# The order of one slot on TensorE, VectorE and ScalarE in a six-layer windowed-attention transformer

## What was changed

The order inside a slot is changed on three engines, and two small pieces of work change engine.

- VectorE: q's sum of the unit before and the rotation of this unit stand right behind the scores' minimum (and the feed-forward's statistics), ahead of residual and gating; the sum of squares and its floor come after those. The rotation now waits for ScalarE's squares. The floor (128x8) is moved from GpSimd to here.
- ScalarE: in a slot with gelus the squares are taken ahead of the first two gelus, and the attention outputs of that slot are kept by VectorE, through the `keep_o` it already has. `square` has two buffers.
- TensorE: output projection, the feed-forward's third up part, v projection, the token transposes and the first up part are done behind the transposes of q and k, and then the scores and the attention outputs.

```diff
-        square = sb("square", [P, 2 * QH, DH])
+        square = sb("square", [P, 2, 2 * QH, DH])
...
         def scalar_keeps_o(n):
-            return n <= UNITS
+            return n <= UNITS and chunk(n, 3) is None
...
# VectorE
-                    dve.tensor_reduce(sumsq[:, r, 0, :], square[:], AX.X, ALU.add).then_inc(ssq_done, 1)
+                    dve.tensor_reduce(sumsq[:, r, 0, :], square[:, u % 2], AX.X, ALU.add).then_inc(ssq_done, 1)
+            def rotate(u):
+                l, t, j = parts(u)
+                r = u % ROT_RING
+                dve.wait_ge(square_done, u + 1)
+                if t == 0:
+                    dve.wait_ge(tables_set, (l + 1) * TILES)
+                tab = tables[:, l % 2, t]
+                heads = QK_PS[:].rearrange("p (s h d) -> p s h d", s=2, h=QH)
+                for side in range(2):
+                    last = dve.tensor_tensor(rot[:, r, :, side * QH:(side + 1) * QH, :],
+                                             heads[:, side, None, :, :].broadcast_to([P, 2, QH, DH]),
+                                             tab[:, side, :, None, :].broadcast_to([P, 2, QH, DH]), ALU.mult)
+                last.then_inc(rot_done, 1)
+            def sum_q(u):
+                q_cos, q_sin = (halves(u, part, 0) for part in range(2))
+                dve.wait_ge(rot_done, u + 1)
+                dve.tensor_tensor(q_cos, q_cos, q_sin[:, :, ::-1, :], ALU.add).then_inc(qsum_done, 1)
+            def floor_sums(u):
+                r = u % ROT_RING
+                dve.wait_ge(ssq_done, u + 1)
+                dve.tensor_scalar(sumsq[:, r, 1, :], sumsq[:, r, 0, :], 1e-24, None, ALU.max).then_inc(floor_done, 1)
...
                 if result(n, "stats") == 0:
                     result_stats(0)
+                if (u := unit(n, K_LAG)) is not None:
+                    sum_q(u)
+                if n < UNITS:
+                    rotate(n)
                 if (f := chunk(n, 4)) is not None:
-                    if squares_first(n):
-                        sum_squares(n)
                     residual(f)
                     invert_sums(n)
...
                     gated(f, 1)
-                if not squares_first(n):
+                if n < UNITS:
                     sum_squares(n)
-                if (u := unit(n, K_LAG)) is not None:
-
-                    q_cos, q_sin = (halves(u, part, 0) for part in range(2))
-                    dve.wait_ge(rot_done, u + 1)
-                    dve.tensor_tensor(q_cos, q_cos, q_sin[:, :, ::-1, :], ALU.add).then_inc(qsum_done, 1)
-                if (u := unit(n, 0)) is not None:
-                    l, t, j = parts(u)
-                    r = u % ROT_RING
...
-                    last.then_inc(rot_done, 1)
+                    floor_sums(n)
...
# GpSimd
-                    pool.wait_ge(ssq_done, u + 1)
-                    pool.tensor_scalar(sumsq[:, r, 1, :], sumsq[:, r, 0, :], 1e-24, None, ALU.max).then_inc(floor_done, 1)
...
# ScalarE
                     act.wait_ge(proj_done, u + 1)
-                    act.activation(square[:].rearrange("p h d -> p (h d)"), QK_PS[:], ACT.Square).then_inc(square_done, 1)
+                    wait(act, ssq_done, u - 1)
+                    act.activation(square[:, u % 2].rearrange("p h d -> p (h d)"), QK_PS[:], ACT.Square).then_inc(square_done, 1)
...
                 if not squares_first(n):
                     keep_o(n)
+                    take_squares(n)
                 if (f := chunk(n, 3)) is not None:
                     gelu(f, 0)
                     gelu(f, 1)
-                if not squares_first(n):
-                    take_squares(n)
...
# TensorE
                     last.then_inc(qkT_done, 1)
-                if (u := unit(n, S_LAG)) is not None:
...
-                    last.then_inc(s_done, 1)
-                if n < UNITS and (f := chunk(n, 3)) is not None:
-                    up(f, 2)
-                if (u := unit(n, V_LAG)) is not None:
...
-                    project(VP_PS[:, 0:QC], l, t, j, slice(2, 3)).then_inc(v_done, 1)
                 if (u := unit(n, Y_LAG)) is not None:
...
                     if j == QUADS - 1:
                         last.then_inc(y_done, 1)
+                if n < UNITS and (f := chunk(n, 3)) is not None:
+                    up(f, 2)
+                if (u := unit(n, V_LAG)) is not None:
+                    l, t, j = parts(u)
+
+                    wait(pe, pT_kept, through(n, PT_LAG))
+                    if n <= PT_LAG:
+                        wait(pe, v_kept, u)
+                    project(VP_PS[:, 0:QC], l, t, j, slice(2, 3)).then_inc(v_done, 1)
+                if (f := chunk(n, 0)) is not None:
+                    to_tokens(f)
+                if (f := chunk(n, 2)) is not None:
+                    up(f, 0)
+                if (u := unit(n, S_LAG)) is not None:
+                    l, t, j = parts(u)
+                    if n <= O_LAG:
+                        pe.wait_ge(qk_kept, u + 1)
+
+                    wait(pe, min_done, u)
+                    for c in range(QH // 2):
+                        for side, g in TURNS:
+                            rows = slice(64 * side, 64 * side + 64)
+                            keys = t * P + g * GQ
+                            last = pe.matmul(S_PS[side][g * GQ:(g + 1) * GQ, c * GK:(c + 1) * GK],
+                                             qk_sb[rows, j, c, WIN + keys:WIN + keys + GQ],
+                                             qk_sb[rows, j, 2 + c, keys:keys + GK], start=True, stop=True)
+                    last.then_inc(s_done, 1)
                 if (u := unit(n, O_LAG)) is not None:
...
                     last.then_inc(o_done, 1)
                 if n >= UNITS and (f := chunk(n, 3)) is not None:
                     up(f, 2)
-                if (f := chunk(n, 0)) is not None:
-                    to_tokens(f)
...
-                if (f := chunk(n, 2)) is not None:
-                    up(f, 0)
```

More of the change, by code:

```diff
@@ L986, in _ @@
                     last.then_inc(qkT_done, 1)
+                if (u := unit(n, Y_LAG)) is not None:
+                    l, t, j = parts(u)
+                    if unit(n, QT_LAG) is None:
+                        pe.wait_ge(o_kept, u + 1)
+                    if j == 0:
+                        pe.wait_ge(attn_in[l % 2], (l // 2 + 1) * NATTN * 16)
+                        wait(pe, y_written, u // QUADS)
+                    for c in range(2):
+                        last = pe.matmul(Y_PS[:, 0:P], wo[:, l % 2, 2 * j + c, :], oT[:, u % O_RING, c * P:c * P + P],
+                                         start=(j == 0 and c == 0), stop=(j == QUADS - 1 and c == 1))
+                    if j == QUADS - 1:
+                        last.then_inc(y_done, 1)
+                if n < UNITS and (f := chunk(n, 3)) is not None:
[10 more added lines that the diff above has]
+                    up(f, 0)
                 if (u := unit(n, S_LAG)) is not None:
```

## The computation

```python
def attn_layer(x, Wqkv, qs, ksc, Wo):
    q, k, v = heads(x @ Wqkv)
    q = l2norm(q) * qs                      # t / max(norm(t), 1e-12)
    k = l2norm(k) * ksc
    q = q * cos * scale + rotate_half(q) * sin * scale
    k = k * cos / scale + rotate_half(k) * sin / scale
    out = local_attention(q, k, v)          # own window of 32 keys and the one before, banded softmax
    return out.reshape(b, n, INNER) @ Wo

def ffn_layer(x, g, bln, W1, b1, W2, b2):
    xn = layernorm(x) * g + bln
    a, gate = split(xn @ W1 + b1)
    return a * gelu(gate) @ W2 + b2

for i in range(6):
    x = attn_layer(shift_tokens(x), ...) + x
    x = ffn_layer(shift_tokens(x), ...) + x
```

## The kernel as it stood

| | |
|---|---|
| time, median of 2 runs | 640.16 us (638.23 to 642.08) |
| time of the profiled execution | 639.5 us |
| its span (the page) | 637.4 us |
| PE busy | 596.9 us (94%) |
| PEld busy | 444.7 us (70%) |
| DVE busy | 510.8 us (80%) |
| ACT busy | 508.0 us (80%) |
| POOL busy | 506.6 us (79%) |
| chain that ended last, by engine | PE 78%, DVE 7%, ACT 4%, SPq 4% |

### Profiler output for the unedited kernel

How to read it: one execution, slowest core, us unless ns; L and a number is a source line. 1 busy time by engine, 2 the same in 40 slices (tenths; PEclk the granted TensorE clock), 3 DMA queues, 4 the chain that set the end, 5 groups by cost and what they waited for, 6 DMA issues and landing times.

```text
span 637.4 us, 18120 instructions; the slowest of 8 cores (633.8 to 637.6 us)
## 1 busy us (share of the span) xinstructions
PE 596.9 (94%) x6240; PEld 444.7 (70%) x6240; DVE 510.8 (80%) x1954; ACT 508.0 (80%) x1685; POOL 506.6 (79%) x642
## 2 busy tenths in 40 slices
PE   6747989999999999999999999999999999999984
PEld 5514767777777777777767777777777777777763
DVE  3377779888899788899888889788888898888745
ACT  1315878988998989988979988989988889988851
POOL 1038989799889898889798889798989797989611
PEclk9859999999999999999999999999999999999985
DMA  6711231351211251211251211341211211211100
GB/s 167 185 48 38 52 84 44 71 150 45 69 54 51 70 147 45 77 39 52 72 147 41 77 45 46 93 130 38 82 46 44 73 45 39 52 39 52 38 13 21
DMA packets 60238, 43.33 MB, mean 68 GB/s; under 512 B 16118, under 2 KB 59252, under 8 KB 60148
## 3 DMA queue, kind: packets, MB, share of 16 engines
q1 hardware_dynamic: 60148, 42.18, 25.0%
HBM read 18.23 MB, written 0.33 MB: 29 GB/s over the span
## 4 chain that ended last, share of the span: by engine, by line
PE 78%; DVE 7%; ACT 4%; SPq 4%; DMA 3%; issue 2%; POOL 1%; POOLq 0%; ACTq 0%
PE bank L882 28%; PE bank L1032 10%; PE bank L997 8%; PE bank L1018 7%; PE bank L970 7%; PE bank L983 7%; PE bank L911 7%; PE bank L933 2%; DVE rot_memory L612 2%; DMA scales<-in_k_scale 2%; ACT probs L813 2%; DMA vs_memory<-raw_memory 1%; ACT square L767 1%; SPq L319 1%; DVE sumsq L547 1%
## 5 line engine op out<-in xcount | busy, mean ns | idle before, releaser
L882 PE MATMUL bank<-wqkv,X 128*128 128x512 f32 x480 | 217.4, 535 | 14.8 <-DVE rot_memory L612 11.3
L677 POOL TENSOR_TENSOR rnorm<-sumsq,half_neg 128x8 f32<-128x8 f32 x120 | 204.7, 1706 | 0.0
L813 ACT ACTIVATE probs<-scores,rowmin 128x96 f32<-128x96 f32 x480 | 173.5, 370 | 0.4 <-DVE rowmin L569 0.2
L612 DVE TENSOR_TENSOR rot_memory<-bank,tables 128x512 f32<-128x512 f32 x240 | 153.7, 681 | 0.9
L653 POOL TENSOR_TENSOR probs<-probs,rsum 128x384 f32<-128x384 f32 x120 | 101.0, 841 | 48.9 <-DVE rsum L552 46.8
L767 ACT ACTIVATE square<-bank 128x512 f32<-128x512 f32 x120 | 71.7, 598 | 66.9 <-PE bank L882 66.7
L569 DVE CUSTOM_DVE_ANT_0 scores<-bank,masks,rnorm 128x96 f32<-128x96 f32 x480 | 120.4, 305 | 1.6 <-PE bank L997 1.6
L547 DVE TENSOR_REDUCE sumsq<-square 128x8 f32<-128x512 f32 x120 | 82.1, 684 | 41.7 <-ACT square L767 39.9
L882 PEld LDWEIGHTS bank<-wqkv,X 128*128 128x128 f32 x480 | 74.4, 191 | 41.2 <-issue 13.9
L668 POOL TENSOR_TENSOR rot_memory<-rot_memory 128x256 f32<-128x256 f32 x120 | 89.4, 745 | 13.8 <-DVE rot_memory L612 13.8
L813 ACT ACTIVATION_READ_ACCUMULATOR probs<-scores,rowmin 128x1 f32 x480 | 94.3, 196 | 0.0
(11 more groups left out here) (91 smaller groups left out, 756.6 us busy)
## 6 DMA issues: line engine op xcount, KB each, us to landing
vs_memory<-raw_memory SPq DMA_DIRECT2D x120, 96.0 KB, 2.0
wqkv<-in_Wqkv SPq DMA_DIRECT2D x24, 384.0 KB, 5.6
vs_memory<-raw_memory SPq DMA_DIRECT2D x120, 64.0 KB, 2.0
wo<-in_Wo SPq DMA_DIRECT2D x6, 512.0 KB, 4.5
vs_memory<-raw_memory SPq DMA_DIRECT2D x96, 32.0 KB, 1.9
w<-in_W SPq DMA_DIRECT2D x6, 341.0 KB
w<-in_W SPq DMA_DIRECT2D x6, 128.0 KB
vs_memory<-no_keys SPq DMA_DIRECT2D x24, 32.0 KB, 1.9
```

The lines of the kernel that those rows point to most:

```text
L612: last = dve.tensor_tensor(rot[:, r, :, side * QH:(side + 1) * QH, :], heads[:, side, None, :, :].broadcast_to([P, 2, QH, DH]), tab[:, sid ...
L677: pool.tensor_tensor(rnorm[:, u % NORM_RING, :], sumsq[:, r, 1, :], half_neg[:, 0:2 * QH], ALU.pow).then_inc(rnorm_done, 1)
L813: last = act.activation(probs[:, u % PROB_RING, h, :], scores[:, u % SCORE_RING, h, :], ACT.Exp, bias=rowmin[:, u % SCORE_RING, h:h + 1], ...
L882: return pe.matmul(dst, X[:, WIN + t * P:WIN + (t + 1) * P], wqkv[:, l % 2, j, columns].rearrange("p a n -> p (a n)"), start=True, stop=True)
```

## Forecast, written ahead of the run

The prediction took TensorE to bound the kernel in the layers (busy 395.43 of 400 us): 640.2 us, minus 24 for its new order, plus 4 lost in slots with gelus, gives 620 us, range 612 to 633 us.

## Measured

Change in run time: +1.1%.

| | before | changed |
|---|---|---|
| time, median | 642.2 us (10 executions) | 648.14 us (11 executions) |
| ratio to before | 1 | 1.0109, 95% interval 1.0074 to 1.0145 |
| span of the page | 637.4 us | 648.0 us |
| PE busy | 596.9 us (94%) | 589.7 us (91%) |
| DVE busy | 510.8 us (80%) | 548.1 us (85%) |

What follows compares the result with a forecast made beforehand.

Steps and rivals of the forecast that it cites:

- Part of the gain is lost in slots with gelus, say 4 us.: Slots with gelus: VectorE and ScalarE, over 90% busy at a shorter span, were to give back about 4 us.
- The prediction's sentence on how it could end slower (655 us): Feed-forward slots: rotation waiting behind ScalarE's squares adds 0.5 us in some 54, switch saving halved to 12 us; slower: chance 0.05.
- 0.2 us from TensorE's order in each of 120 slots.: TensorE: one return from 64-row or 96-row to 128-row operands per slot instead of two, 24 us saved in all.
- the entry from the scores into the outputs costs no more than it did: TensorE: going from scores into outputs was assumed to cost no more than the outputs' earlier entry; no extra time.
- The rotation's earlier place counts as nothing.: VectorE: the earlier rotation frees the projection's bank earlier, counted as no gain since TensorE hardly waits.
- GpSimd nearly full at 4.19 us a slot, freed by the floor's move.: GpSimd in plain slots: losing the 0.24 us floor would let it go at 3.95 us, just the new TensorE slot.
- VectorE's added work, 15 to 20 us.: VectorE: gaining the floor and 18 copies of outputs was to add some 15 to 20 us of work.
- Nothing for the end of the kernel.: Behind the last projection: the forecast's sum had no term for any change there.

## Review

### Why the prediction was wrong

**The main cause of the loss.** In the slots with gelus ScalarE now takes the squares ahead of the gelus. It does its work in program order, so it first waits for the projection (1.21 us in the slot shown by the trace), then squares (0.60 us), and only then loads the gelu's table (1.28 us) and does the gelus; before, table load and gelus ran while the projection did. TensorE's third part of the feed-forward's up projection needs those gelus and waits for them. That made each of these slots 0.83 to 0.90 us longer, 13.7 us in the 16 of them that take squares. With the squares' place alone put back the changed kernel took 637.49 us, ratio 0.992 to the kernel before, instead of 1.011; with the squares' place alone changed in the kernel before it took 656.93 us, ratio 1.023.

The prediction's sum was 24 us gained in 120 slots and 4 us lost with the gelus. In the traces the sum is: 8.6 us gained in all slots without gelus, 13.7 us lost in those with gelus, and 2.7 us lost behind the last projection, of which the prediction had nothing. Together that is 7.7 us slower; the measured ratio of 1.011 is 7 us.

- *"Part of the gain is lost in slots with gelus, say 4 us."* This is the step that failed, and it turned the sign: the loss there was 13.7 us. The 4 us were taken from shares (VectorE and ScalarE over 90% busy) instead of from the order of the slot. ScalarE was not too full: its busy time was 507.7 us, as before. It was made to wait for the projection at a point where it had other work ready. The prediction's sentence on how it could end slower (655 us) named the squares, but as something that the rotation waits for on VectorE, not as something that the gelus wait behind on ScalarE; with the squares behind the gelus VectorE waits longer for them (18.6 us against 9.0) and the kernel is faster. So that this forecast came near the measured 648 us is luck. ScalarE's rows of the kernel before could have told it: it loaded the table at 304.80 us, as its slot's projection began at 304.84.
- *0.2 us from TensorE's order in each of 120 slots.* Too large by more than half. Plain slots went from 4.13 to 4.03 us, and two slots in 20, which took 4.01 us before, did not get shorter. The reason for the missing half is that the v projection shares its bank with the transposed probabilities and waits for ScalarE's copy of them. In the order before, the scores stood between and covered that wait; now only the output projection does, and the weight load, released 0.05 us after the copy, stands bare. Where the v projection wrote to another bank, plain slots took 3.92 us. Of these 0.21 us, 0.18 us are the v projection's (0.63 to 0.45 us); the rest is about the wait for the bank of the q and k projection, told below. That the entry from the scores into the outputs costs no more than it did, as I assumed, agrees with the chain: 0.49 and 0.61 us for the two blocks, before and after. The Trainium skill, page "TensorE: Matmul & The Clock Gate", section "The mechanism" of its Part 3, says that a weight load can be pulled ahead of matmuls in flight, into a background buffer. The trace agrees for a load that waits for nothing: with a bank of its own the v projection's load starts at 289.80 us, 0.10 us before its matmul and while the output projection's matmuls are still on record, and with the shared bank at the same time as its matmul.
- *The rotation's earlier place counts as nothing.* Wrong: without it plain slots gain nothing. With TensorE's new order alone the kernel took 640.87 us (ratio 0.998, its interval from 0.994 to 1.003) and plain slots stayed at 4.13 us, since the round of projection, squares, sum of squares, q's sum and rotation takes 4.14 us and the projection's bank is not free sooner. The rotation ahead of the sum of squares takes the 0.69 us of that sum, and q's sum with it, out of the round. I had judged by TensorE's waits, and a round that is about as long as TensorE's own work shows almost none: in the kernel before the plain slots' projections already started 0.15 us behind the rotation's end, as with TensorE's new order alone, but TensorE was held up for only some 0.05 us ahead of most of them.
- *GpSimd nearly full at 4.19 us a slot, freed by the floor's move.* Not what held the slot: with the floor back on GpSimd plain slots still took 4.03 us.
- *VectorE's added work, 15 to 20 us.* It was work added, as I said, but its size was wrong: the busy time rose by 37 us. The 120 floors took 28.5 us (238 ns each, as the lines view says); GpSimd's row for one floor, 0.24 us, times 120 would have given that. The outputs kept by VectorE were 22 copies instead of 6, 16 more of 0.42 us, some 7 us, and q's sum went from 440 to 524 ns in the mean, 10 us more. (These records overlap others in part, so they add up to more than 37.) VectorE's share of the chain went from 7% to 20%. In the changed kernel the chain from 280 to 299 us runs through VectorE (start, us, what):

```profile
288.39 0.60 DVE sumsq L547
289.01 0.17 DVE sumsq L572
289.18 0.33 DVE tables L407
289.51 0.09 DVE rsum L577
```

- *Nothing for the end of the kernel.* From the last projection to the end the kernel before took 43.7 us, and so did the one with only the squares' place changed; the six kernels with TensorE's new order took 45.6 to 46.6 us. So TensorE's order costs 2 to 3 us there. Which wait it is was not isolated.

Without the squares' cost the change is worth 5 us (ratio 0.992) and not 24. Nor would a shorter plain slot be enough: with the v projection's bank apart, 23 slots were 0.11 us shorter and the total was no lower. By the traces most of it came back in two slots of each 20. In one, a transfer of v's rows holds up ScalarE's copy of v and with it TensorE (0.53 us on average, against 0.35 us in the changed kernel). In the other TensorE waits 0.12 us for VectorE. This is read from the waits and not shown by a run that takes them away, and whether VectorE, 90% busy between 200 and 600 us, would set the next limit stays open.

### What to carry to other kernels

On an engine that works in order, an instruction that waits for a fresh result does not belong ahead of work that is ready, above all not ahead of a table load that another engine's next step hangs on: read what ends at the slot's start and what that engine could do meanwhile. Before counting a gain on the engine that is always busy, add up each round that frees a buffer (here projection, squares, their sum, q's sum, rotation); where one equals the present slot, it takes over as soon as that engine gets faster. And when a block is moved, look at what its own waits were covered by.

### What the runs showed of the hardware

- A 128-row block behind a 64-row or 96-row one costs TensorE about 0.2 us more than behind another 128-row block (q and k projection 1.05 against 0.86 us, v projection 0.63 against 0.43 us). With both kinds of small blocks side by side, and the v projection in a bank of its own, the v projection took 0.45 us in plain slots. What in the return costs the 0.2 us, no run here tells.
- The wait for ScalarE's copy ahead of the v projection's weight load cost 0.11 us a slot (4.03 against 3.92 us), though the copy ended (317.25) before the record of the matmuls ahead did (317.46): the load started 0.05 us after the copy and no earlier than its own matmul.
- Switching ScalarE between exp and gelu took one table load, 1.28 us each time; the Trainium skill, page "ScalarE activation tables: per-element evaluation and per-set limits", section "What a function is on this engine", has two functions of different sets one load of 1283 ns apart, and the trace agrees: the gelu starts 0.01 to 0.02 us behind the load. The kernel before hid the load ahead of the gelus behind the projection.
